# Merging the attention prologue into the Mamba steps of an eight-core Trainium2 kernel

## The chip, the cores and the metric

The kernel runs as one program on the 8 NeuronCores of one Trainium2 chip. The time is the device time of the slowest core in microseconds (us). All arithmetic is fp32. Cores do not talk to each other; a pair of cores shares one image of the batch of four, one core for each half of the result.

## The reference, cut to what matters

```python
# layer 0: non-local block on x (4, 256, 56, 56), n = 3136 positions, c = 128
theta, phi, g = conv1x1(x, w_theta, b_theta), conv1x1(x, w_phi, b_phi), conv1x1(x, w_g, b_g)
attention = (theta.T @ phi) / n
out = conv1x1((attention @ g.T).T, w_rec, b_rec)
x = batchnorm(out) + x
# layer 1: x reinterpreted as sequences of 56 tokens with 256 features
y1 = mamba(x.reshape(b * h, w, c), ...1);  y2 = mamba(x.reshape(b * w, h, c), ...2)
out = einsum('oc,bchw->bohw', cat_conv_w, concat([y1, y2])) + cat_conv_b + x

def mamba(u):                                  # u: (L = 56, 256) per sequence
    x, z = split(u @ in_w.T)                   # 512 + 512
    x = silu(conv_b + causal conv of x, 4 taps per channel)
    dt_raw, Bm, Cm = split(x @ xp_w.T)         # 16 + 16 + 16
    dt = softplus(dt_raw @ dt_w.T + dt_b)
    h = exp(dt * A) * h + (dt * x) * Bm        # 16 states a channel, along the sequence
    y = (sum over states of h * Cm + x * D) * silu(z)
    return y @ out_w.T
```

Because there is no softmax, layer 0 is linear in x once the 256x256 Gram matrix of x is known: the kernel folds it all into one 256x256 matrix K and a constant per channel, and u = K x + constant is the image that layer 1 reads.

## The kernel before, in words

**Prologue** (`prologue`, L95 to L326, a block of its own). ScalarE's queue loads the image twice: `xt`, positions on the partitions, in five parts (L171 to L173), then `xb`, channels on the partitions, in two halves (L174 to L176). SyncE's queue loads `l0` (all weights of layer 0 and an identity matrix) first of all at L147, and after the last half of `xb` the Mamba weights `w[0]`, `w[1]` and `cat_t`. TensorE sums the Gram matrix over 25 blocks of 128 positions (L208, L209), and a chain of small matmuls and copies (L215 to L249, L307 to L322) makes K in two versions `kn[0]`, `kn[1]`, one for each part of the image. Then come 14 pieces ("quarters", L252 to L262): for each half of the output channels (128) and each of 7 chunks of 448 positions two matmuls of 128x448. ScalarE adds the constant (L191) into one of four buffers, and SyncE stores it to `u_image` in DRAM (L164). At the end ScalarE makes exp(A_log) (L195), VectorE negates it (L326), and the block ends: every engine waits there for the others.

**Steps** (`mambas`, L395 to L1078). A second block follows. There are 16 steps, 8 tiles for each of the two Mambas. A tile is 7 sequences (T = 392 tokens); flattened, that is 392 x 256 numbers, which are exactly 32 channels of `u_image` (32 x 3136). A step has 32 slots: 4 channel blocks of 128 times 8 pairs of states. For each slot GpSimd makes `dbx` = dt\*x\*B (L1051), ScalarE two decays exp(dt\*A) into PSUM (L820), VectorE two scans (L980), and one of VectorE (L988), GpSimd (L1059) or ScalarE (L800) multiplies by C; TensorE sums (L722, L712). The dictionary `SCHEDULE` fixes by hand at which slot of TensorE and of ScalarE each small job of the next tile stands ("front" items x0 to x3, convolutions c0 to c3, xp, dt0 to dt3, r0; tokens t0, t1). The jobs share three PSUM banks in the fixed order of `number`: a job waits until ScalarE has emptied the bank of the job three before it.

**Before the first slot** of step 0 the front of tile 0 is made with nothing beside it (PRELUDE, L453; L728 to L733 on TensorE, L907 to L918 on ScalarE): turn the tokens (L690, L898), per block an input projection (L576, L837) and a convolution as four matmuls with diagonal taps (L589, L839), one Silu over all four blocks (L863), x_proj (L597, L828 to L830), four dt projections (L606, L842), one Softplus over all four blocks (L870), an Exp table load (L871), the tokens of tile 1, and `cut` (L851), which waits for GpSimd's `make_dtx` (L1042). VectorE builds the tap matrices and skip matrices (L993, L998).

**SyncE's queue in the steps.** `spread_bc(t)` (L501 to L517) stores the rows of B and C to DRAM and loads them back broadcast over 128 partitions: eight loads of B (392 KB each) and eight of C (256 KB each), where the C loads stand five behind the B loads (C_BEHIND). Each load of a later step waits until GpSimd or VectorE has finished with the old rows; in step 0 there is nothing to wait for but the queue. `load_tokens(t)` (L499) and `store(t)` (L522) stand between them. SyncE issues in program order.

`weigher(n)` says who multiplies by C: GpSimd in slots 2, 3, 6, 11, 14, 17, 20, 27. The rings are short: `dbx` has 4 buffers, so GpSimd may be four slots ahead of the scans; PSUM holds the states of two slots, so decays of slot n wait for the weighing of slot n - 2.

## Time and profile before

| | us |
|---|---|
| median of 3 runs | 1362.27 |
| lowest, highest | 1347.36, 1402.98 |
| profiled execution, its own time | 1339.7 |
| its span on the slowest core (core 2) | 1337.9 |
| prologue block, to the first instruction of the steps | 61.9 |
| first decay of step 0 | 101.65 |
| end of C's row on ScalarE; first broadcast load | 90.6; 92.56 |
| GpSimd's first product of step 0 | 99.39 |
| GpSimd's first product of step 1 | 179.07 |

### The profile page before, as it was taken

Reading aid. Unit: us, or ns where it says so; the run is one execution under the profiler, and the core shown is the slowest. Engines: PE = TensorE matmul, PEld = TensorE weight load, DVE = VectorE, ACT = ScalarE, POOL = GpSimd, SP = SyncE. Lnnn points to the kernel's source line nnn. Section 1 sums busy time; section 2 is a strip of 40 time slices with the busy share of each in tenths; the row PEclk is TensorE's granted clock in tenths of the full one; section 3 lists DMA queues with packets and bytes.
Section 4 is the critical chain, followed back from the end, with each engine's and each line's share of the span. In section 5 each row is a group of like instructions: output and inputs, shape, how many; then the busy total and the mean of one; then the engine's idle time right before and its main releaser. Section 6 shows DMA issues by size and latency. Waiting matters only on the chain.

```text
span 1337.9 us, 16137 instructions; the slowest of 8 cores (1315.9 to 1337.9 us)
## 1 busy us (share of the span) xinstructions
PE 1076.7 (80%) x4611; PEld 737.7 (55%) x4611; DVE 1124.0 (84%) x1764; ACT 1017.8 (76%) x2054; POOL 1130.6 (85%) x677
## 2 busy tenths in 40 slices
PE   7878678687878787887978797988889898697575
PEld 5435455555556565655555564655566565455453
DVE  1207798999999898989898997999999797989992
ACT  0346888888887979889787978888886877878770
POOL 0009899999999999999999898999999798999990
PEclk9988789898979999798989898898978677988778
DMA  8725070706133250507042350906254160704202
GB/s 260 239 92 128 17 157 0 181 1 155 26 99 83 60 122 31 150 1 180 1 129 52 84 112 21 165 9 148 47 107 89 44 144 0 159 18 121 54 16 90
DMA packets 73354, 120.19 MB, mean 90 GB/s; under 512 B 6705, under 2 KB 54706, under 8 KB 73010
## 3 DMA queue, kind: packets, MB, share of 16 engines
q1 hardware_dynamic: 72002, 112.66, 35.4%
q10 hardware_dynamic: 1264, 6.50, 1.6%
q8 instruction: 37, 0.61, 0.2%
q14 instruction: 51, 0.42, 0.1%
HBM read 109.23 MB, written 9.90 MB: 89 GB/s over the span
## 4 chain that ended last, share of the span: by engine, by line
PE 23%; ACT 19%; DVE 19%; POOL 16%; issue 12%; DMA 4%; SPq 0%; POOLq 0%; DVEq 0%; ACTq 0%
POOL dbx L1051 14%; DVE mamba_ps L980 9%; DVE hs L980 6%; PE mamba_ps L589 6%; ACT mamba_ps L820 5%; PE mamba_ps L722 5%; DVE hc L988 4%; ACT hc L800 3%; DMA c_all<-bc_scratch 3%; PE mamba_ps L576 3%; POOL hc L1059 2%; PE mamba_ps L578 2%; ACT hc L788 2%; ACT L871 1%; ACT L870 1%
## 5 line engine op out<-in xcount | busy, mean ns | idle before, releaser
L1051 POOL TENSOR_TENSOR dbx<-dtx,b_all 128x774 f32<-128x774 f32 x512 | 926.2, 1839 | 70.9 <-DVE hs L980 64.3
L980 DVE TENSOR_TENSOR_SCAN mamba_ps<-mamba_ps,dbx 128x387 f32<-128x387 f32 x768 | 690.2, 950 | 37.2 <-ACT mamba_ps L820 37.1
L820 ACT ACTIVATE mamba_ps<-dt,w 128x387 f32<-128x387 f32 x1024 | 559.9, 587 | 102.9 <-DVE hc L988 96.7
L722 PE MATMUL mamba_ps<-ident,hc 128*128 128x128 f32 x1728 | 276.2, 301 | 59.1 <-ACT ytr L883 36.2
L980 DVE TENSOR_TENSOR_SCAN hs<-mamba_ps,dbx 128x387 f32<-128x387 f32 x256 | 229.9, 944 | 86.8 <-ACT mamba_ps L820 86.7
L722 PEld LDWEIGHTS mamba_ps<-ident,hc 128*128 128x128 f32 x1728 | 224.7, 155 | 125.5 <-ACT ytr L883 45.2
L988 DVE TENSOR_TENSOR hc<-mamba_ps,c_all 128x256 f32<-128x256 f32 x608 | 223.3, 408 | 10.1 <-DMA c_all<-bc_scratch 10.1
L589 PE MATMUL mamba_ps<-x,taps 128*128 128x392 f32 (+3 forms) x512 | 183.0, 502 | 4.6 <-ACT x L837 4.6
L1059 POOL TENSOR_TENSOR hc<-hs,c_all 128x512 f32<-128x512 f32 x128 | 159.4, 1245 | 1.6 <-DMA c_all<-bc_scratch 1.6
L589 PEld LDWEIGHTS mamba_ps<-x,taps 128*128 128x128 f32 x512 | 97.4, 198 | 64.2 <-issue 11.3
L576 PE MATMUL mamba_ps<-u,w 128*128 128x392 f32 x256 | 104.4, 545 | 31.7 <-ACT x L837 26.8
L712 PE MATMUL mamba_ps<-hc,ident 128*128 128x256 f32 x320 | 101.0, 455 | 27.7 <-ACT ytr L883 24.4
L623 PE MATMUL mamba_ps<-ident,hc 128*128 128x128 f32 x320 | 65.2, 339 | 54.5 <-ACT hc L788 54.5
L712 PEld LDWEIGHTS mamba_ps<-hc,ident 128*128 128x128 f32 x320 | 71.1, 230 | 58.0 <-ACT ytr L883 30.6
L800 ACT ACTIVATE hc<-mamba_ps,c_turned 128x128 f32<-128x128 f32 x320 | 88.9, 372 | 15.6 <-PE mamba_ps L623 15.6
L597 PE MATMUL mamba_ps<-x,w 128*48 128x392 f32 x128 | 63.2, 654 | 45.6 <-ACT x L863 45.6
L1042 POOL TENSOR_TENSOR dtx<-dt,x 128x784 f32<-128x784 f32 x32 | 59.6, 1862 | 37.4 <-ACT dt L870 37.4
L576 PEld LDWEIGHTS mamba_ps<-u,w 128*128 128x128 f32 x256 | 48.9, 206 | 62.7 <-ACT x L837 30.6
L623 PEld LDWEIGHTS mamba_ps<-ident,hc 128*128 128x128 f32 x320 | 44.4, 170 | 69.2 <-ACT hc L788 68.8
L788 ACT COPY hc<-mamba_ps 128x512 f32<-128x512 f32 x80 | 47.1, 589 | 39.3 <-DVE mamba_ps L980 39.3
L578 PE MATMUL mamba_ps<-u,w 128*128 128x256 f32 x256 | 69.5, 406 | 2.7 <-DVE sz L965 2.7
L648 PE MATMUL mamba_ps<-w,sz 128*128 128x256 f32 x256 | 66.4, 418 | 0.5 <-DVE sz L965 0.5
(120 smaller groups left out, 955.9 us busy)
## 6 DMA issues: line engine op xcount, KB each, us to landing
b_all<-bc_scratch SPq DMA_DIRECT2D x128, 392.0 KB, 5.6
c_all<-bc_scratch SPq DMA_DIRECT2D x128, 256.0 KB, 9.6
utok<-u_image SPq DMA_DIRECT2D x16, 392.0 KB
y_scratch<-ytok SPq DMA_DIRECT2D x16, 256.0 KB, 2.1
w<-in_w SPq DMA_DIRECT2D x2, 1932.0 KB, 10.7
u_image<-uo SPq DMA_DIRECT2D x14, 224.0 KB, 2.3
xt<-in_xt ACTq DMA_DIRECT2D x3, 642.5 KB, 12.3
xb<-in_x ACTq DMA_DIRECT2D x1, 1792.0 KB, 20.9
```

The source lines that it names most:

```text
L576: ins = nc.tensor.matmul(b[:, 0:T], win(scan_of(t), k, c0), u[t % 2][:, k * T:(k + 1) * T], start=(k == 0), stop=(k == 1))
L578: ins = nc.tensor.matmul(b[:, 0:NEEDED], win(scan_of(t), k, c0), view(u[t % 2], k * T, NEED), start=(k == 0), stop=(k == 1))
L589: ins = nc.tensor.matmul(seqs(b[:, 0:T])[:, :, back:SEQ], taps[:, k:k + 128], seqs(blk(x[t % 2], j))[:, :, 0:SEQ - back], start=(back == 0 ...
L623: ins = nc.tensor.matmul(b[:, k * 128:(k + 1) * 128], hc[n % HC_RING][:, k * 128:(k + 1) * 128], ident[:, :], start=(k == 0), stop=(k == 2 ...
L712: ins = nc.tensor.matmul(y_ps[:, 0:NEEDED], ident[:, :], hc[n % HC_RING][:, e * NEEDED:(e + 1) * NEEDED], start=(g == 0 and e == 0), stop= ...
L722: ins = nc.tensor.matmul(y_ps[:, c * 128:(c + 1) * 128], hc[n % HC_RING][:, e * NEEDED + c * 128:e * NEEDED + (c + 1) * 128], ident[:, :], ...
L800: ins = nc.scalar.activation(hc[n % HC_RING][:, k:k + 128], b[:, k:k + 128], ACT.Copy, scale=c_turned[t % 2][:, col:col + 1])
L820: nc.scalar.activation(ps[:, state(n, e):state(n, e) + LIVE], blk(dt[t % 2], j)[:, 0:LIVE], ACT.Exp, scale=w[scan_of(t)][:, c:c + 1]).then ...
L980: nc.vector.tensor_tensor_scan(dst, h, dbx[n % BX_RING][:, e * T:e * T + LIVE], 0.0, ALU.mult, ALU.add).then_inc(scan_done, 1)
L988: nc.vector.tensor_tensor(view(hc[n % HC_RING], e * NEEDED, [[1, NEEDED]]), view(ps, state(n, e), NEED), view(c_all, (2 * g + e) * NEEDED, ...
L1051: nc.gpsimd.tensor_tensor(view(dbx[n % BX_RING], 0, live), view(dtx, j * T, [[0, 2], [1, LIVE]]), view(b_all, 2 * g * T, live), ALU.mult). ...
L1059: nc.gpsimd.tensor_tensor(hc[n % HC_RING][:, :], view(hs[(so_far("pool", n) - 1) % HS_RING], 0, states), view(c_all, 2 * g * NEEDED, packe ...
```

## The change

1. **One block.** `prologue` and `mambas` become one function `program`; there is no point between them where all engines wait for each other. Buffers of the prologue overlie those of the steps (`xt` on `c_all`, `x[1]`, `dt[1]`; `l0` and its neighbours on `b_all`; `xb` on a buffer `late` that later holds `part` and `src`).
2. **Loads.** `xt` comes in seven parts, of 1, 2, 3, 4, 5, 6 and 4 blocks. `l0` is issued only when the second part of `xt` has landed. `w[0]` is loaded after `xb`; `w[1]` and `cat_t` only after the tokens of tile 1 have been asked for. The load of `part` moves from the start of step 0 to step 4.
3. **The image in 15 rounds** instead of 14 pieces. A round is one PSUM bank. Rounds 0 to 3 make channels 0 to 31 and 32 to 63, with 3 or 4 chunks of positions side by side in groups of 32 columns of TensorE (output partitions 0, 32, 64, 96). Rounds 4 to 10 are 128 channels of one chunk, rounds 11 to 14 64 channels of one or two chunks. Rounds 0 to 4 stand before the front of tile 0; rounds 5 and 6 (p0, p1) behind it; the others (g0 to g4, f0, f1) have slots in step 0, and the last one in step 1. Each round from 4 on has one of two buffers (`spare` and `skip[1]`), so it waits for the store of the round two before it.
4. **Constants** per round layout: four instead of two small matmuls in each version of K, on rows repeated by two copies on VectorE and two on ScalarE.
5. **The front of tile 0** (`FIRST_FRONT`): x0, x1, x2, x3 stand one after the other; VectorE convolves blocks 0 to 2 (`first_conv`), TensorE only block 3. Silu goes block by block, x_proj's four matmuls each wait for their block, Softplus goes block by block straight from PSUM. The tables are loaded ahead by hand. The tokens of tile 1, r0 and rounds 5, 6 are taken by ScalarE behind the decays of slots 0 and 1.
6. **SyncE in step 0**: the row of B is stored as soon as it is there, B's loads do not wait for C's row, and C's loads stand one behind B's loads instead of five. Stores of rounds 5 to 9 stand behind all sixteen loads.

```diff
-XT_PARTS = (0, 4, 9, 14, 19, XT_BLOCKS)
+XT_PARTS = (0, 1, 3, 6, 10, 15, 21, XT_BLOCKS)
+GROUPS = (64, 192, 0, 32)
+ROUNDS = [(32, c0, chunks) for c0 in (0, 32) for chunks in ((0, 1, 2), (3, 4, 5, 6))]
+ROUNDS += [(128, 64, (i,)) for i in range(7)]
+ROUNDS += [(64, 192, chunks) for chunks in ((0, 1), (2,), (3, 4), (5, 6))]
+QUICK, FREE_BANKS = 4, 5
+ROUND_OF = {(0, name): FREE_BANKS + i for i, name in enumerate(("p0", "p1", "g0", "g1", "g2", "g3", "g4", "f0", "f1"))}
+ROUND_OF[1, "f0"] = len(ROUNDS) - 1
...
 SCHEDULE = {
+    ... "g0": (1, 2) ... "g1": (6, 7) ... "g2": (11, 12) ... "g3": (16, 17) ... "g4": (20, 21) ...
...
+FIRST_FRONT = ("x0", "x1", "x2", "x3", "c3", "xp", "dt0", "dt1", "dt2", "dt3")
...
+        spare = sb("spare", IMG)
+        held = lambda r: sz[r // 2][:, r % 2 * IMG:(r % 2 + 1) * IMG] if r < QUICK else (spare if (r - QUICK) % 2 == 0 else skip[1])[:, 0:IMG]
...
-        PRELUDE = [(0, n) for n in TURN + FRONT] + [(1, n) for n in TURN]
+        PRELUDE = [(0, n) for n in TURN + FIRST_FRONT + ("r0",)] + [(1, n) for n in TURN] + [(0, "p0"), (0, "p1")]
...
+                def store_round(r):
+                    m, c0, chunks = ROUNDS[r]
+                    wait_round_taken(sp, r)
+                    dst = u_img[c0:c0 + m, chunks[0] * IMG:(chunks[0] + len(chunks)) * IMG].rearrange("c (h n) -> h c n", h=len(chunks))
+                    stored = quick_stored[r // 2] if r < QUICK else u_stored[(r - QUICK) % 2]
+                    sp.dma_start(dst, held(r)[0:m * len(chunks), :]).then_inc(stored, 16)
...
+                sp.wait_ge(x_ready[1], 16)
+                sp.dma_start(w[0][:, :], a["w1"]).then_inc(w_in[0], 16)
+                store_round(0)
+                store_round(1)
+                load_tokens(0)
+                for r in range(2, FREE_BANKS):
+                    store_round(r)
                 load_tokens(1)
...
                 for t in range(STEPS):
                     if first(t):
+                        store_rows(t)
                         spread_bc(t)
+                        for name in ("p0", "p1", "g0", "g1", "g2"):
+                            store_round(ROUND_OF[t, name])
+
+                        store_rows(t + 1)
+                        store_round(ROUND_OF[t, "g3"])
+                        load_tokens(t + 2)
+                        store_round(ROUND_OF[t, "g4"])
+                        spread_bc(t + 1)
+                        continue
...
+                def image_round(b, r):
+                    m, c0, chunks = ROUNDS[r]
+                    for k in range(2):
+                        for h, i in enumerate(chunks):
+                            ins = nc.tensor.matmul(b[h * m:(h + 1) * m, 0:IMG], kn[version_of(r)][:, k * CH + c0:k * CH + c0 + m],
+                                                   xb[:, k * NPOS + i * IMG:k * NPOS + (i + 1) * IMG], start=(k == 0), stop=(k == 1))
+                    ins.then_inc(round_made if r < FREE_BANKS else work_ready, 1)
...
+                def take_round(r):
+                    m, c0, chunks = ROUNDS[r]
...
+                    if r >= QUICK:
+                        upto(act, u_stored[(r - QUICK) % 2], 16 * ((r - QUICK) // 2))
+                    col = version_of(r) * len(GROUPS) + GROUPS.index(c0)
+                    signal = round_taken if r < FREE_BANKS else work_free[Item(*ITEM_OF[r]).slot]
+                    nc.scalar.activation(held(r)[0:parts, :], b[0:parts, 0:IMG], ACT.Identity, bias=kc[0:parts, col:col + 1]).then_inc(signal, 1)
...
+                take_tokens(0, 0)
+                take_tokens(0, 1)
+                for j in range(DB):
+                    take_front(0, f"x{j}")
+                    if j == 2:
+                        first_silu_x(0)
+                for j in range(1, DB):
+                    first_silu_x(j)
+                nc.scalar.preload_act_table_set(SOFTPLUS_SET)
+                take_front(0, "xp")
+                for j in range(DB):
+                    first_softplus(j)
+                nc.scalar.preload_act_table_set(EXP_SET)
+                cut(0, 0)
...
                     for n in range(SLOTS):
                         decays(SLOTS * t + n)
+                        if first(t) and n == 0:
+                            take_front(0, "r0")
+                            take_tokens(1, 0)
+                            take_tokens(1, 1)
+                            take_round(ROUND_OF[0, "p0"])
+                        if first(t) and n == 1:
+                            take_round(ROUND_OF[0, "p1"])
...
+                def first_conv(j):
+                    it = Item(0, f"x{j}")
+                    dve.wait_ge(work_free[it.slot], it.freed())
+                    tap = lambda back: w[0][:, W_CW + j * DCONV + DCONV - 1 - back:W_CW + j * DCONV + DCONV - back]
+                    nc.vector.tensor_scalar(blk(dt[0], j), blk(x[0], j), tap(0), w[0][:, W_CB + j:W_CB + j + 1], ALU.mult, ALU.add).then_inc(conv_made, 1)
+                    for back in range(1, DCONV):
+                        dve.wait_ge(conv_made, DCONV * j + back)
+                        h = seqs(blk(dt[0], j))[:, :, back:SEQ]
+                        nc.vector.scalar_tensor_tensor(h, seqs(blk(x[0], j))[:, :, 0:SEQ - back], tap(back), h, ALU.mult, ALU.add).then_inc(conv_made, 1)
```

## Rows read from the trace of the kernel before

**Rows 1.** Busy time in stretches: step 0 and step 1.
```profile
99.00:179.00 80.00, 56.58 (x216) 37.58 (x217) 62.87 (x94) 61.07 (x121) 70.59 (x42) 0.78 0.40 90
179.00:252.00 73.00, 57.02 (x270) 38.78 (x269) 68.72 (x107) 61.62 (x125) 70.39 (x43) 0.94 0.36 83
```
Its columns: stretch, length; busy us (count) of PE, PEld, DVE, ACT and POOL in this order; granted clock; share of the DMA engines; GB/s.

**Rows 2.** The same view: from x_proj's rows of tile 0 to the first decays.
```profile
90.60:101.65 11.05, 6.58 (x19) 3.54 (x19) 0.00 (x0) 7.71 (x14) 2.18 (x2) 0.57 0.51 169
```

**Rows 3.** Timeline, prologue: first and last Gram block, constants, the image.
```profile
8.96 1.22 PE L208 MATMUL pro_ps<-xt 128*128 128x257 f32 x2 [8.96 <-DMA xt<-in_xt]
...
27.93 0.60 PE L208 MATMUL pro_ps<-xt 128*128 128x257 f32 x2
...
35.70 0.50 PE L249 MATMUL pro_ps<-l,r_sb 128*128 128x1 f32 x4
...
37.38 21.29 PE L260 MATMUL pro_ps<-xb,kn 128*128 128x448 f32 x56
```

**Rows 4.** Timeline of ScalarE: the take of a piece, the first Silu.
```profile
39.17 0.63 ACT L191 ACTIVATE uo<-pro_ps,kn 128x448 f32<-128x448 f32 x1 [4.11 <-PE pro_ps L260]
...
82.54 1.28 ACT L863 ACT_TABLE_LOAD   x1
83.83 1.51 ACT L863 ACTIVATE x<-x 128x1568 f32<-128x1568 f32 x1
```

**Rows 5.** Timeline of TensorE, the front of tile 0.
```profile
73.98 2.79 PE L576 MATMUL mamba_ps<-u,w 128*128 128x392 f32 x8
76.61 5.29 PE L589 MATMUL mamba_ps<-x,taps 128*128 128x392 f32 x16
85.40 4.44 PE L597 MATMUL mamba_ps<-x,w 128*48 128x392 f32 x8 [3.50 <-ACT x L863]
...
91.17 4.72 PE L606 MATMUL mamba_ps<-rows,w 17*128 17x392 f32 x8 [0.19 <-ACT rows L830]
```

**Rows 6.** Timeline of VectorE: first scans of step 0; a 448-column sum at the end.
```profile
103.24 1.83 DVE L980 TENSOR_TENSOR_SCAN mamba_ps<-mamba_ps,dbx 128x387 f32<-128x387 f32 x2 [36.02 <-ACT mamba_ps L820]
109.03 0.76 DVE L988 TENSOR_TENSOR hc<-mamba_ps,c_all 128x256 f32<-128x256 f32 x2 [3.97 <-DMA c_all<-bc_scratch]
...
117.72 0.76 DVE L988 TENSOR_TENSOR hc<-mamba_ps,c_all 128x256 f32<-128x256 f32 x2 [1.07 <-DMA c_all<-bc_scratch]
...
1326.33 0.62 DVE L1035 TENSOR_TENSOR part<-mamba_ps,part 128x448 f32<-128x448 f32 x1 [15.97 <-PE mamba_ps L773]
```

**Rows 7.** Timeline of SyncE's queue: broadcast of B and C in step 0.
```profile
92.56 3.31 SPq L511 DMA_DIRECT2D b_all<-bc_scratch  x6
...
99.22 11.92 SPq L517 DMA_DIRECT2D c_all<-bc_scratch  x6
```

**Rows 8.** DMA view of 92 to 126 us: rate in 40 slices; issues, us to landing.
```profile
GB/s 15 41 236 118 229 196 236 303 203 192 262 402 328 110 94 19 91 41 76 201 93 207 402 398 374 130 205 166 180 98 206 165 118 166 118 170 90 34 40 0
...
c_all<-bc_scratch SPq DMA_DIRECT2D x8, 256.0 KB, 15.1
```

**Rows 9.** Timeline of GpSimd: dtx of step 0, dbx of slot 7, dtx of step 1.
```profile
99.39 1.84 POOL L1042 TENSOR_TENSOR dtx<-dt,x 128x784 f32<-128x784 f32 x1 [37.42 <-ACT dt L870]
...
116.42 1.84 POOL L1051 TENSOR_TENSOR dbx<-dtx,b_all 128x774 f32<-128x774 f32 x1
...
179.07 1.85 POOL L1042 TENSOR_TENSOR dtx<-dt,x 128x784 f32<-128x784 f32 x1
```

**Rows 10.** DMA issues of the first 200 us: Mamba weights, image stores.
```profile
w<-in_w SPq DMA_DIRECT2D x2, 1932.0 KB, 10.7
u_image<-uo SPq DMA_DIRECT2D x14, 224.0 KB, 2.3
```

**Rows 11.** The page, costliest groups: GpSimd's products and its weighing.
```profile
L1051 POOL TENSOR_TENSOR dbx<-dtx,b_all 128x774 f32<-128x774 f32 x512 | 926.2, 1839 | 70.9 <-DVE hs L980 64.3
...
L1059 POOL TENSOR_TENSOR hc<-hs,c_all 128x512 f32<-128x512 f32 x128 | 159.4, 1245 | 1.6 <-DMA c_all<-bc_scratch 1.6
```

**Rows 12.** Who waited for whom in step 0: us in total, times, longest.
```profile
POOL dbx L1051 <- DVE hs L980: 7.2, 4, 4.3
```

More of the change, by code:

```diff
@@ new lines, in spread_bc @@
+                def spread_bc(t):
+                    sp.wait_ge(b_stored, 16 * t + 16)
+                    if not first(t):
+                        sp.wait_ge(c_stored, 16 * t + 16)
+                    behind = 1 if first(t) else C_BEHIND
+                    for k in range(GP + behind):
+                        if k < GP:
+                            load_b(t, k)
+                        if k >= behind:
+                            if first(t) and k == behind:
+                                sp.wait_ge(c_stored, 16)
+                            load_c(t, k - behind)
@@ L725, in sums @@
                     ins.then_inc(sums_done, 1)
+                for b in range(XT_BLOCKS):
+                    if b in XT_PARTS:
+                        pe.wait_ge(xt_ready[XT_PARTS.index(b)], 16)
+                    if b == XT_PARTS[5]:
+                        pe.wait_ge(chain, DIAG_MADE)
+                        nc.tensor.matmul(bank(SCALE_BANK), ones, diag, start=True, stop=True).then_inc(made_pe, 1)
+                    ends = {"start": b == 0, "stop": b == XT_BLOCKS - 1}
+                    xt, at = xt_at(b)
+                    g_first = nc.tensor.matmul(bank(G_BANKS[0])[:, 0:XT], xt[:, at:at + 128], xt[:, at:at + XT], **ends)
+                    g_second = nc.tensor.matmul(bank(G_BANKS[1])[:, 0:XT - 128], xt[:, at + 128:at + 256], xt[:, at + 128:at + XT], **ends)
```

600 lines of the change are left out of this document (330 added, 270 removed), and 8 rows, old and new, of the table SCHEDULE.

## The prediction

> **What bounds the kernel now.** I read the busy times by stretch first. In a step GpSimd is busy 70 to 71 us of 73 [rows 1]; by its two main groups a step costs it 32 x 1.84 + 8 x 1.245, and with two dtx of 1.84 that is 72.5 us [rows 9, 11]. VectorE has 69, TensorE 57 to 61. So the steps are GpSimd's, and nothing here makes its work less. A microsecond can be won only where GpSimd stands still: before its dtx at 99.39, and in step 0, which lasts 79.7 us (99.39 to 179.07) against 73 to 74 later [rows 1, 9]. All of the change lies there. Then I read the timelines engine by engine up to that dtx. The Gram blocks follow each other on TensorE without a gap, the image's 56 passes of 0.38 us too; the front of tile 0 is a chain that goes back and forth between TensorE and ScalarE [rows 2 to 5].
>
> **Gram blocks.** TensorE waits until 8.96 for a part of four blocks that shares the engines with 832 KB of l0. The first part is now one block, alone. A store of similar size lands 2.3 us after issue [rows 10], and the issue is at 0.7, so I put the start at 3.5 to 4. The last block ended at 28.4 after 25 blocks [rows 3]: 4 slow ones of 1.25 us, the rest at 0.65. The same 19.4 us from 3.5 end at 22.8: **-5.6** (-3 if l0, issued later, delays the scale matrix in front of block 15; -6.5 at best). The total bytes ahead of the second half of xb are unchanged; that half is there at 28.7, before its use at 37.
>
> **Constants.** Four instead of two per version; two matmuls are 4 records and 0.5 to 0.6 us [rows 3], and the image cannot begin before those of version 1 are through, as they now stand ahead of it: the first round starts 10.3 us after the Gram's end, not 9.0: **+1.3** (0.5 to 2). The copies of rows lie beside the K matmuls. Start of round 0: 33.1 instead of 37.4.
>
> **Rounds 0 to 4.** They are 6, 8, 6, 8 and 2 matmuls, 60 passes in all. No row shows matmuls in different column groups at once, so I bound it: one after the other, 60 x 0.376 = 22.6 us; wholly side by side, 4 rounds of 4 passes plus 4, 20 x 0.376 = 7.5 us. Each matmul is two passes on the same columns, and these follow each other in order; then only the second pass of one and the first of the next overlap, 7 + 9 + 7 + 9 + 4 = 36 passes, **13.5 us**, my value. TensorE would then be ready for tokens at 46.6. The tokens' own way: rounds 0 and 1 made at 39.1, ScalarE 0.8 [rows 4], store 0.4 + 2.3 [rows 10], load 0.4 + some 3 (392 KB against the store's 224): 46.1. So S, the turning of tokens, is 46.6 (43 to 56) instead of 61.9: the sum so far is **-15.3** (-19 to -6). w1, asked for at 28.7 when xb is in, takes at most 10.7 [rows 10] and has landed by 39.4; the tap matrices (16 x 0.2 us) are built behind it in that time.
> The Trainium skill ("TensorE: Matmul & The Clock Gate", section "Measured speedup vs the span model") gives 2.38 times for three column tiles. By it rounds 0 to 3 would take about 9 us with round 4, and the tokens' way would set S at about 44; no row here shows a packed fp32 matmul of two passes.
>
> **Front of tile 0.** Before, from S to the dtx, 37.5 us. Now: tokens 2.0; four projections at 1.32 (two were 2.63 at full clock, row at 73.98) end at S + 7.3; copy; the one convolution left on TensorE, 2.6, ends at S + 10.7. Three convolutions, 7.8 us, are gone from TensorE [rows 5]. VectorE's are 1 + 3 instructions of about 390 columns; a sum of 448 took 0.62, a scan of 387 0.92 [rows 6], so 2.3 us a block (3.3 at most) and three are done at S + 10.9, the same moment. The last block's Silu is done at S + 12.2, the last quarter of x_proj (1.1 of 4.44) at S + 13, the Softplus table is in by S + 13.4, B's row at S + 13.6: before it was S + 28.4. What went is 1.28 + 1.51 for table and Silu, three quarters of x_proj, and the waits between [rows 4, 5]. dt projections as before, 1.18 each at the half clock of that stretch [rows 2, 5]; Softplus follows each by 0.5, and dtx needs only the first two: S + 17.6. **-19.9** (-22 to -15). Decays begin at S + 21.6, behind the fourth Softplus and a table of 1.28; GpSimd has a lead of four slots and does not feel that.
>
> **Step 0: B and C rows.** The first load is asked for at S + 15.4. Before, six B and one C (2608 KB) had landed at 109.03, 16.5 us after 92.56, and eight B and five C (4416 KB) at 117.7 [rows 6, 7]: about 1.5 us plus 1 us for 185 KB. VectorE waited 4.0 + 1.1 us for C there, with GpSimd's ring full. With C one behind B, C's first row is there at S + 22.6 and these waits go; but B's last pair now stands behind six C loads, 4672 KB, and lands at S + 42.4. GpSimd would like it at S + 34.6 (dbx of slot 7 was 17.0 us after dtx, 116.42 against 99.39 [rows 9]). That alone is +8.
>
> **Step 0: a new wait.** ScalarE's take of g0 (round 7) stands at slot 2 and uses the buffer of p0 (round 5), so it waits until p0 is stored. That store stands in SyncE's program order behind all sixteen broadcasts. Before, the queue took the last of these only at 111.2, 18.6 us after the first, and bytes moved until about 124.3, C loads taking 15.1 us to land [rows 7, 8]. So the store is issued at about S + 35 and lands between S + 37 (if it overtook) and S + 46.5 (in order). I take S + 46.5. The Trainium skill ("DMA: Bandwidth & Descriptors", section "Queues, rings and completion order") says that each engine consumes a ring's descriptors in order; by it the store is behind the C rows, too. ScalarE gets to g0 at about S + 31. Behind it on ScalarE stand the decays of slot 3 and all else; VectorE stops after scan 2, GpSimd after dbx 6, TensorE without banks. Decays at S + 47.2, scan 3 done at S + 49.5, dbx of slot 7 at S + 49.6, 32 us after dtx and not 17: **+15** (+8 at the early end, where B's rows bound; +17 at most). It holds the 8 for B, they don't add.
>
> **Step 0: more work.** Rounds 5 to 13 are 44 passes, 16.5 us at full clock, 33 at half, on a TensorE busy 56.6 us of 80 at a granted clock of 0.78 [rows 1], and nine takes of 0.63 on ScalarE (61 of 80 busy). Most lies in TensorE's gaps; g2 and g3 stand just ahead of z2 and dt2, on which Silu and Softplus of tile 1 wait, and GpSimd already lost 7.2 us in step 0 to late scans [rows 12]. One round each, 1.5 us: **+3** (0 to +15). Tokens of tile 2 are asked for at slot 17 and due at 21: 9 us for about 6. w2 and cat_t (3 MB) load while the front runs; the load of part moves to step 4, where SyncE has slack: nothing.
>
> **Sum.** -15.3 - 19.9 + 15 + 3 = **-17.2**. The profiled execution took 1339.7 (span 1337.9); it becomes 1322.5. The median of the runs is 1362.3, 22.6 above it, as the steps scatter with the granted clock; against the median the forecast is **1345**.
>
> **Rivals.**
> (1) *No store wait that matters.* The store lands early, B's rows come at the pace of before, step 0 costs +3 only, or the column groups run wholly side by side as well: -15.3 - 19.9 + 3 = -32, **1330**. For it: one load was faster than 185 KB/us in single slices (402 GB/s [rows 8]). Against: program order, and sixteen loads that took 31 us to move.
> (2) *Column groups give nothing.* S = 56 instead of 46.6, the rest as forecast: -8, **1354**. For it: each pass has its own weight load. Against: the skill's figure above.
> (3) *TensorE becomes the bound of step 0*, the case that ends slower. Column groups give nothing, the clock stays at half after the long wait, the 44 passes cost 33 us: 56.6 + 33 = 90 us busy, and with the 15 us in which ScalarE frees no bank step 0 lasts some 105 to 112. It decides once TensorE's part passes 94.4 us, the 79.7 plus the forecast's 15 lost to waiting. Step 0 +30, wait included, +12 where Silu and Softplus come late: -6 - 20 + 42 = +16, **1378**. For it: clock 0.78 in step 0. Against: packed rounds keep the clock up, and 23 us of gaps exist.
>
> **Chances.** Forecast 0.50, (1) 0.24, (2) 0.15, (3) 0.08, other 0.03. Two per cent, which is about what a measurement of this kernel can tell from no change, is 27 us. (1) is mostly past it, 0.22, and an overlap a little better than mine with a shorter wait adds 0.05: faster 0.27. Slower by 27 needs (3) at its worst: 0.04. The rest, 0.69, lies within. The range takes the terms' ends, -38 to +11, and the scatter of the median (1347 to 1403), cut to 8 in 10: 1318 to 1366.
>
> **What would show it.** First Gram block by 4 us; the first turning of tokens at 44 to 48 (56: rival 2); first dtx at 62 to 66; on ScalarE a wait of 10 us or more for a u_image store ahead of the decays of slot 3, with GpSimd idle behind dbx of slot 6 (none: rival 1); step 0 between 92 and 100 us, later steps 73 as now. The forecast is wrong if the wait isn't there, or if step 0 is over 105 us with TensorE busy through it.

## The result, and the profile after

The changed kernel takes **1358.9 us** (median of 21 runs, 1339.5 to 1404.8), the kernel before 1363.1 (21 runs, 1331.0 to 1403.0). The ratio is **1.0106, 95% interval 1.0060 to 1.0152**; it comes from the undisturbed executions alone, which is why it can lie above one while the two medians, taken over all runs, do not. So the change costs about 1%: less than the 2% that I named as the bound, but not nothing. I had forecast a gain of 1.3%. The median lies inside my range of 1318 to 1366, but that range was drawn for the scatter of the runs; the direction was wrong. Both profiled executions say the same: the spans' mean over eight cores is 1345.3 after and 1327.2 before.

I read the columns of GpSimd first, in every core: when the tokens are turned, when the first dtx starts, when dbx of slot 7 starts, how long each step lasts from dtx to dtx. Means over the eight cores, in us, each start taken from the timelines:

| kernel | round 0 | tokens turned | first dtx | dbx 7 after dtx | step 0 | step 1 | step 4 |
|---|---|---|---|---|---|---|---|
| before | 37.7 | 62.6 | 99.0 | 17.8 | 77.6 | 74.0 | 75.1 |
| after | 36.4 | 50.5 | 71.3 | 30.2 | 102.7 | 79.8 | 81.0 |
| own buffers | 37.8 | 52.6 | 73.5 | 26.9 | 88.5 | 76.5 | 80.0 |
| small work on ScalarE | 37.3 | 51.3 | 70.8 | 32.7 | 99.6 | 73.7 | 75.4 |
| split stores | 37.8 | 49.3 | 69.5 | 31.3 | 100.8 | 77.6 | 79.7 |
| half rounds | 38.1 | 53.0 | 74.6 | 30.6 | 99.8 | 77.3 | 80.3 |
| late weights | 38.0 | 52.4 | 73.2 | 32.1 | 102.3 | 78.9 | 80.5 |
| own buffers, C behind | 37.5 | 51.8 | 71.7 | 23.0 | 88.3 | 78.3 | 80.2 |
| all mends | 37.2 | 48.4 | 68.1 | 22.2 | 86.9 | 73.8 | 76.8 |
| all mends, again | 37.1 | 48.1 | 67.4 | 21.6 | 86.1 | 73.8 | 76.3 |
| all mends, half rounds | 37.8 | 49.1 | 69.2 | 21.7 | 86.0 | 74.3 | 74.4 |

The first two rows hold the part of the loss that I can place: the first dtx comes 27.7 us earlier, step 0 takes 25.1 longer, steps 1 and 4 take 5.8 and 5.9 longer. That is +9.1, within the +8 to +20 of the ratio's interval. The two spans' means differ by 18.1. The other 9.1 lie in the rest of the span, 4.4 of them in step 3. That rest is 1010.5 us here and 1001.4 before, but 998.6 to 1007.0 in the six kernels of the table with one or two edits, so I don't count it to the change.

Stretches of step 0, step 1 and step 4 of core 0, with the columns of [rows 1], and a stretch inside step 0:

```profile
71.40:176.00 104.60, 77.63 (x267) 46.19 (x265) 63.47 (x94) 66.23 (x131) 71.01 (x42) 0.71 0.38 96
176.00:258.40 82.40, 73.08 (x289) 48.72 (x288) 73.00 (x108) 63.37 (x129) 70.79 (x43) 0.76 0.34 78
412.20:494.50 82.30, 70.69 (x271) 48.23 (x270) 73.52 (x111) 62.25 (x126) 70.72 (x44) 0.73 0.39 96
84.00:101.00 17.00, 4.23 (x11) 2.01 (x9) 2.05 (x3) 0.68 (x2) 10.22 (x6) 0.67 0.88 242
```

GpSimd has the same 71 us of work in each step, as in [rows 1]; the steps around it have grown. From 25 us behind the dtx to the end of step 0, TensorE was granted a clock of 0.69 to 0.73 in all eight cores of this profile and was busy 63 us; in the kernel before it was 0.80 to 0.89 and 37 us. In the last stretch above ScalarE works 0.68 us of 17, VectorE 2, TensorE 4. ScalarE's timeline, with its waits in brackets, names what it waits for, and SyncE's queue shows where that stands:

```profile
82.50 1.10 ACT L827 ACTIVATE banks<-dt,w 128x387 f32<-128x387 f32 x2
100.32 0.63 ACT L896 ACTIVATE skip<-banks,kc 128x448 f32<-128x448 f32 x1 [16.72 <-DMA u_image<-skip]
```
```profile
84.81 3.15 SPq L390 DMA_DIRECT2D c_all<-bc_scratch  x2
88.01 2.06 SPq L353 DMA_DIRECT2D u_image<-skip  x1
90.12 2.08 SPq L353 DMA_DIRECT2D u_image<-spare  x1
```

This is the wait that I forecast: g0's take stands behind the store of p0, and that store behind the last broadcasts. It lasts 16.7 us here and 9.0 to 16.7 over the cores. It ends at 100.3, which is 28.9 us after the dtx, where the forecast had it; that it fits to the tenth is luck, as over the cores it ends 22.8 to 28.9 us after (mean 26.5). GpSimd's timeline shows B's rows first, then the wait:

```profile
71.39 1.85 POOL L1221 TENSOR_TENSOR dtx<-dt,x 128x784 f32<-128x784 f32 x1 [70.54 <-ACT dt L914]
78.11 1.82 POOL L1230 TENSOR_TENSOR dbx<-dtx,b_all 128x774 f32<-128x774 f32 x1 [4.88 <-DMA b_all<-bc_scratch]
...
96.01 1.81 POOL L1230 TENSOR_TENSOR dbx<-dtx,b_all 128x774 f32<-128x774 f32 x1 [1.58 <-DMA b_all<-bc_scratch]
...
104.04 1.82 POOL L1230 TENSOR_TENSOR dbx<-dtx,b_all 128x774 f32<-128x774 f32 x1 [5.04 <-DVE hs L1071]
...
176.08 1.85 POOL L1221 TENSOR_TENSOR dtx<-dt,x 128x784 f32<-128x784 f32 x1
```

The rows of TensorE that answer to [rows 3, 5]: first Gram block, scale matrix, last Gram block, round 0, round 4, the tokens, tile 0:

```profile
3.31 1.22 PE L673 MATMUL banks<-c_all 128*128 128x257 f32 x2 [3.31 <-DMA c_all<-in_xt]
...
19.27 1.10 PE L670 MATMUL banks<-b_all 128*128 128x512 f32 x2 [2.58 <-DVE b_all L1134]
...
26.55 0.38 PE L674 MATMUL banks<-dt 128*128 128x129 f32 x2
...
36.52 1.33 PE L594 MATMUL banks<-late,ytok 128*32 128x448 f32 x9
...
42.66 1.77 PE L594 MATMUL banks<-late,ytok 128*128 128x448 f32 x4
51.13 1.54 PE L627 MATMUL banks<-ident,utok 98*128 98x98 f32 x8 [6.70 <-DMA utok<-u_image]
53.33 8.37 PE L496 MATMUL banks<-u,w 128*128 128x392 f32 x16 [0.67 <-ACT u L946]
```

Two more rows answer to [rows 11, 12]: the page's group of dbx, where GpSimd's idle time ahead of it has grown from 70.9 to 118.8 us, and the waits of step 0 with the stall's share among them:

```profile
L1230 POOL TENSOR_TENSOR dbx<-dtx,b_all 128x774 f32<-128x774 f32 x512 | 926.2, 1837 | 118.8 <-DVE hs L1071 93.5
```
```profile
POOL dbx L1230 <- DVE hs L1071: 15.8, 5, 5.7
POOL dbx L1230 <- DMA b_all<-bc_scratch: 11.9, 6, 4.9
```

And what I had not looked for at all, in VectorE's timeline of steps 1 and 4, with GpSimd's products beside it:

```profile
194.50 3.90 DVE L1105 TENSOR_SCALAR w<-w 128x64 f32<-128x64 f32 x1
...
430.43 4.66 DVE L1089 TENSOR_SCALAR skip<-ident,w 128x128 f32<-128x128 f32 x4
```
```profile
194.73 3.62 POOL L1230 TENSOR_TENSOR dbx<-dtx,b_all 128x774 f32<-128x774 f32 x2
...
430.78 3.64 POOL L1230 TENSOR_TENSOR dbx<-dtx,b_all 128x774 f32<-128x774 f32 x2
```

The negation of 128 x 64 values takes 0.20 us in the prologue and 3.90 here. It begins just ahead of two products of GpSimd and ends with them (198.40 against 198.35); in step 4 the first of the four did the same, and the other three took 0.28 each. It isn't so in every core. In five the negation took 3.7 to 4.1 us, in core 5 it took 1.6 and in cores 4 and 7 it took 0.3, also beside a busy GpSimd. Core 4, VectorE and then GpSimd:

```profile
190.29 0.30 DVE L1105 TENSOR_SCALAR w<-w 128x64 f32<-128x64 f32 x1
```
```profile
189.29 1.26 POOL L1238 TENSOR_TENSOR hc<-hs,c_all 128x512 f32<-128x512 f32 x1
190.48 3.66 POOL L1230 TENSOR_TENSOR dbx<-dtx,b_all 128x774 f32<-128x774 f32 x2
```

There it ended where one instruction of GpSimd ended and the next began.

### The profile page after: what moved, and what is told of

It is laid out like the page before. It is cut to its first block, busy times and chain, and to the rows that moved or that the text cites. A ratio compares the mean times of both kernels' runs of the same rounds, so it can differ in the third digit from the quotient of the medians.

```text
span 1356.7 us, 16226 instructions; the slowest of 8 cores (1329.2 to 1356.7 us)
## 1 busy us (share of the span) xinstructions
PE 1109.8 (82%) x4651; PEld 751.0 (55%) x4651; DVE 1139.2 (84%) x1777; ACT 1014.3 (75%) x2055; POOL 1130.9 (83%) x677
## 4 chain that ended last, share of the span: by engine, by line
PE 25%; DVE 20%; ACT 19%; POOL 16%; issue 13%; DMA 4%; SPq 1%; POOLq 0%; DVEq 0%; ACTq 0%
POOL dbx L1230 13%; DVE banks L1071 9%; DVE hs L1071 6%; PE banks L659 5%; ACT banks L827 5%; PE banks L509 4%; DVE hc L1079 4%; ACT hc L806 3%; PE banks L531 3%; PE banks L498 2%; POOL hc L1238 2%; PE banks L496 2%; ACT hc L794 2%; PE banks L522 2%; ACT L882 1%
## 5 line engine op out<-in xcount | busy, mean ns | idle before, releaser
L1230 POOL TENSOR_TENSOR dbx<-dtx,b_all 128x774 f32<-128x774 f32 x512 | 926.2, 1837 | 118.8 <-DVE hs L1071 93.5
L1071 DVE TENSOR_TENSOR_SCAN banks<-banks,dbx 128x387 f32<-128x387 f32 x768 | 690.5, 951 | 26.1 <-ACT banks L827 25.9
L827 ACT ACTIVATE banks<-dt,w 128x387 f32<-128x387 f32 x1024 | 558.8, 585 | 97.9 <-DVE hc L1079 84.2
L1071 DVE TENSOR_TENSOR_SCAN hs<-banks,dbx 128x387 f32<-128x387 f32 x256 | 230.2, 945 | 120.7 <-ACT banks L827 118.6
L659 PE MATMUL banks<-ident,hc 128*128 128x128 f32 x1728 | 281.6, 305 | 52.8 <-ACT ytr L926 29.9
L659 PEld LDWEIGHTS banks<-ident,hc 128*128 128x128 f32 x1728 | 228.0, 157 | 125.7 <-ACT ytr L926 39.7
L1079 DVE TENSOR_TENSOR hc<-banks,c_all 128x256 f32<-128x256 f32 x608 | 223.8, 410 | 0.0
L509 PE MATMUL banks<-x,taps 128*128 128x392 f32 x488 | 183.2, 522 | 4.4 <-ACT x L846 4.2
L509 PEld LDWEIGHTS banks<-x,taps 128*128 128x128 f32 x488 | 96.3, 205 | 63.8 <-issue 26.9
L496 PE MATMUL banks<-u,w 128*128 128x392 f32 x256 | 104.4, 547 | 23.1 <-ACT x L846 22.4
L548 PE MATMUL banks<-ident,hc 128*128 128x128 f32 x320 | 68.8, 354 | 65.9 <-ACT hc L794 50.0
L1221 POOL TENSOR_TENSOR dtx<-dt,x 128x784 f32<-128x784 f32 x32 | 59.5, 1861 | 70.5 <-ACT dt L914 70.5
L649 PE MATMUL banks<-hc,ident 128*128 128x256 f32 x320 | 100.4, 453 | 20.3 <-ACT ytr L926 17.7
L522 PE MATMUL banks<-x,w 128*48 128x392 f32 x128 | 64.8, 668 | 41.7 <-ACT x L874 41.7
L548 PEld LDWEIGHTS banks<-ident,hc 128*128 128x128 f32 x320 | 47.1, 178 | 81.2 <-ACT hc L794 64.4
L794 ACT COPY hc<-banks 128x512 f32<-128x512 f32 x80 | 47.0, 587 | 38.1 <-DVE banks L1071 38.1
## 6 DMA issues: line engine op xcount, KB each, us to landing
late<-in_x ACTq DMA_DIRECT2D x1, 1344.0 KB, 21.7
```

Source lines behind the costliest of these rows:

```text
L496: ins = nc.tensor.matmul(b[:, 0:T], win(scan_of(t), k, c0), u[t % 2][:, k * T:(k + 1) * T], start=(k == 0), stop=(k == 1))
L509: ins = nc.tensor.matmul(seqs(b[:, 0:T])[:, :, back:SEQ], taps[:, k:k + 128], seqs(blk(x[t % 2], j))[:, :, 0:SEQ - back], start=(back == 0 ...
L548: ins = nc.tensor.matmul(b[:, k * 128:(k + 1) * 128], hc[n % HC_RING][:, k * 128:(k + 1) * 128], ident[:, :], start=(k == 0), stop=(k == 2 ...
L649: ins = nc.tensor.matmul(y_ps[:, 0:NEEDED], ident[:, :], hc[n % HC_RING][:, e * NEEDED:(e + 1) * NEEDED], start=(g == 0 and e == 0), stop= ...
L659: ins = nc.tensor.matmul(y_ps[:, c * 128:(c + 1) * 128], hc[n % HC_RING][:, e * NEEDED + c * 128:e * NEEDED + (c + 1) * 128], ident[:, :], ...
L827: nc.scalar.activation(ps[:, state(n, e):state(n, e) + LIVE], blk(dt[t % 2], j)[:, 0:LIVE], ACT.Exp, scale=w[scan_of(t)][:, c:c + 1]).then ...
```

## The experiments

Theory at the outset: the front's gain is paid back by the store wait in step 0 (with a longer rest of the step in its train), and by the two small pieces of work that moved into steps 1 and 4. Rivals were TensorE's additional rounds, and the loads of weights beside the broadcasts. Beside these experiments the kernel before took 1340.3 to 1343.5 us in the median and not 1363.1, so it is the ratios that can be compared with the result, not the times.

**Own buffers.** Rounds 7 and 8 get the buffers of rounds 2 and 3, whose stores are long done.

```
+        own = {QUICK + 3: sz[1][:, 0:IMG], QUICK + 4: sz[1][:, IMG:2 * IMG]}
...
+                    if r in own:
+                        act.wait_ge(quick_stored[1], 32)
-                    if r >= QUICK:
+                    if r >= QUICK and r not in own:
```

> Edit to the changed kernel: rounds 7 and 8 (g0, g1) each get a free buffer (halves of sz[1]) instead of waiting for the store of rounds 5 and 6. Theory A (the store wait ahead of the decays of slot 3 is what lengthens step 0): ScalarE's wait of 9 to 17 us for u_image<-skip is gone; what bounds then is the landing of B's rows, so dbx of slot 7 starts about 24 us after the first dtx, not 32.6, and step 0 lasts 94 to 96 us instead of a mean of 102.7; the ratio falls by about 0.006. Rival B (rows of B or TensorE would have held step 0 back anyway): the wait is gone, but step 0 stays within 3 us of 102.

Step 0 took 88.5 us, 14.2 less (12 to 13.5 between cores of like granted clock, as a table below shows), and the kernel 1337.7 us: ratio to the kernel before 0.9965 (0.9909 to 1.0022). ScalarE takes g0 at once, and GpSimd's slot 7 then waits for B's row and not for a scan (timelines of ScalarE and GpSimd, another core):

```profile
82.83 0.63 ACT L899 ACTIVATE sz<-banks,kc 128x448 f32<-128x448 f32 x1 [1.34 <-PE banks L595]
```
```profile
97.92 1.82 POOL L1233 TENSOR_TENSOR dbx<-dtx,b_all 128x774 f32<-128x774 f32 x1 [0.51 <-DMA b_all<-bc_scratch]
```

Slot 7 came only 3.3 us earlier; the other 11 us lie behind it, where the stretch from dbx of slot 7 to the next dtx went from 72.5 to 61.6. So the store wait cost more than it shows. My reading is that tile 1's front stands while ScalarE stands, and is late at the end of the step; that link was not tried by itself.

**Small work on ScalarE.** The negation and the skip matrices of Mamba 2 go from VectorE to ScalarE, at the same slots; a limit on the values that changes none of them is left out.

```
+                        if t == 1 and n == 5:
+                            nc.scalar.activation(h, h, ACT.Copy, scale=-1.0).then_inc(a_ready, 1)
+                        if t == 4 and n == 5:
+                            for j in range(DB):
+                                ins = nc.scalar.activation(skip[1][:, j * 128:(j + 1) * 128], ident[:, :], ACT.Copy, scale=w[1][:, W_D + j:W_D + j + 1])
```

> Edit to the changed kernel: the two small VectorE jobs among the scans (negating A of Mamba 2, 128x64, in step 1, and its skip matrices, four 128x128, in step 4) go to ScalarE; the minimum with A_TOP of Mamba 2 is left out, which changes no value here. Theory A (such an instruction of VectorE waits for GpSimd's running products and holds up the scans: 3.9 us for an instruction that took 0.20 alone): steps 1 and 4 fall from about 80 and 81 us (mean over cores) to 74 to 76 each, together 9 to 13 us. Rival B (steps 1 and 4 are long for another reason: the load of part in step 4, the late stores in step 1): both stay at 79 to 81.

Steps 1 and 4 took 73.7 and 75.4 us, 6.1 and 5.6 less; the ratio to before is 0.9958 (0.9898 to 1.0018). ScalarE needs no more than VectorE does undisturbed (its groups by line):

```profile
L1016 ACT ACTIVATE skip<-ident,w 128x128 f32<-128x128 f32 x4 | 1.3, 421 | 0.0
...
L1012 ACT ACTIVATE w<-w 128x64 f32<-128x64 f32 x1 | 0.3, 279 | 0.0
```

**One small operation in each step of the kernel before.** To price it by itself, the kernel before gets one VectorE operation of 128 x 128 at slot 5 of each step but the first, its result unused; once its source lies in SBUF, once in PSUM.

```
+                        if not first(t) and n == 5:
+                            dve.wait_ge(scan_done, 2 * q + 2)
+                            nc.vector.tensor_scalar_mul(idle[:, :], ident[:, :], 1.0)
```

> Edit to the kernel before: in each of steps 1 to 15 VectorE runs one more tensor_scalar of 128x128, from SBUF to SBUF, in slot 5 ahead of its weighing; it took 0.28 us when nothing else ran. Theory A (it waits until GpSimd's instructions leave a gap): the instruction takes 2 to 6 us and each such step gets 3 to 6 us longer, 45 to 90 us in all, time 1385 to 1430. Rival B (it only adds its own time): 15 x 0.3, under 5 us in all.

> The same edit to the kernel before, at the same place, but the added tensor_scalar of 128x128 reads PSUM and writes SBUF. Theory A (only an instruction that takes SBUF on both sides in this form has to wait for GpSimd): about 0.3 us each, no step longer by over 1 us, time within 10 us of the kernel before. Rival B (any instruction that writes SBUF among the scans, or the added wait for the scans, breaks the pace): as slow as the run with SBUF.

The tile's own view of each (duration least, median, most in ns):

```profile
L1023 DVE TENSOR_SCALAR idle<-ident x15: 226/4604/4632, 201.2 to 1309.1; 128x128 f32<-128x128 f32 x15
```
```profile
L1023 DVE TENSOR_SCALAR idle<-mamba_ps x15: 291/292/293, 196.9 to 1255.8; 128x128 f32<-128x128 f32 x15
```

From SBUF it mostly takes 4.6 us here (core 0, the slowest) and the kernel 1402.4 in its one run; from PSUM it takes 0.29 in all 120 cases of the eight cores, and the kernel 1356.9 (median of three, the lowest 1345.9), against 1340.3 for the kernel before. The steps of the profiles are the surer witness, since runs scatter by more than 15 times 0.29: the mean of steps 1 to 14 over the eight cores is 74.6 us before, 75.2 with the PSUM form and 77.9 with the SBUF form, 3.3 more for each operation. GpSimd's timeline shows what those 4.6 us are: VectorE's operation starts at 201.16 and ends at 205.76, and GpSimd works without a gap until 205.68, then waits.

```profile
200.87 1.23 POOL L1064 TENSOR_TENSOR hc<-hs,c_all 128x512 f32<-128x512 f32 x1
202.06 3.62 POOL L1056 TENSOR_TENSOR dbx<-dtx,b_all 128x774 f32<-128x774 f32 x2
208.24 1.82 POOL L1056 TENSOR_TENSOR dbx<-dtx,b_all 128x774 f32<-128x774 f32 x1 [2.55 <-DVE hs L981]
```

Here VectorE gets on only when GpSimd has run out of work; and GpSimd runs out because VectorE's scans no longer come. Over the eight cores that happened in 73 of the 120 cases, which took 3.1 to 4.6 us. In the other 47 the operation took 0.2 to 1.3 us and ended with one instruction of GpSimd, though the next one followed at once. A core with most of its cases of this second kind:

```profile
L1023 DVE TENSOR_SCALAR idle<-ident x15: 490/1029/4617, 194.2 to 1272.5; 128x128 f32<-128x128 f32 x15
```

The steps follow it: 79.6 us with a case of the first kind, 75.4 with one of the second. The negation in step 1 does the same in the five edited kernels that leave it on VectorE: 26 cores with 3.9 to 4.1 us had a step 1 of 79.5 us, 4 with 1.6 to 1.7 one of 75.7, and 10 with 0.3 to 0.5 one of 73.8. What decides between the two kinds was not found. The Trainium skill ("SBUF — State Buffer", section "Who interferes with whom") says that the two engines share a pair of ports as an exclusive lock, that operations like tensor_scalar can use it, and that whoever issues first holds it for its whole instruction while the other blocks fully. The 47 cases agree with that; in the 73 VectorE was blocked through two or three instructions of GpSimd and not one.

**Split stores.** Rounds 0 to 3 are stored one chunk of the image at a time (32 rows of 448) in place of one transfer of 3 or 4 chunks.

```
+                        for h, i in enumerate(chunks):
+                            sp.dma_start(u_img[c0:c0 + m, i * IMG:(i + 1) * IMG], held(r)[h * m:(h + 1) * m, :]).then_inc(stored, 16)
```

> Edit to the changed kernel: the stores of rounds 0 to 3 are issued as one DMA for each chunk (32 partitions x 448) instead of one DMA for 3 or 4 chunks. Theory A (the DMA with 3 or 4 as its outermost extent runs on few engines, 80 GB/s at a DMA share of 0.2): the stores land 2 to 4 us after issue instead of 6, the tokens of tile 0 are turned at 47 to 48 us instead of 51.1 and the first dtx comes 3 to 4 us earlier, at 67 to 68. Rival B (the two stores wait behind the load of w1): no change of the turning, 51 us.

In the changed kernel the first store is issued at 38.93 and the load of tokens that waits for both at 46.86, 7.9 us on. Split, it is 4.9 (SyncE's queue; 4.5 to 4.9 over the cores), although seven issues take longer than two:

```profile
42.02 3.66 SPq L355 DMA_DIRECT2D u_image<-sz  x7
46.95 0.33 SPq L372 DMA_DIRECT2D utok<-u_image  x1
```

From round 0 to the tokens it took 11.5 us and not 14.1. The DMA view of the changed kernel between 36 and 56 us says why: in 40 slices the 16 engines are some 20% busy while those stores run, at about 79 GB/s.

```profile
DMA  0000000002212222222110002974336862222111
GB/s 0 0 0 16 0 0 0 0 11 25 29 25 68 79 75 79 79 100 97 75 61 0 0 16 78 213 270 159 120 65 115 272 197 100 79 82 68 57 61 50
```

The Trainium skill ("DMA: Bandwidth & Descriptors", section "Why a DMA increments its semaphore by 16 and not by 1") says that a transfer uses as many engines, up to 16, as divide its slowest dimension. With 3 and 4 chunks outermost that is 3 and 4 of 16, and the trace's digit 2 agrees.

**Half rounds.** This leaves out the second half of the sum over input channels in rounds 7 to 14, so 18 of the 44 passes that the rounds have in step 0.

```
-                    for k in range(2):
+                    for k in range(2 if r < FREE_BANKS + 2 else 1):
```

> Edit to the changed kernel: rounds 7 to 14 leave out the second of the two halves of the sum over input channels, so half of their matmuls; all waits and copies stay. Theory A (after the store wait, step 0 is longer because TensorE has the rounds to do): the stretch from dbx of slot 7 to the end of step 0 falls from 72 us (core 0) to 66 or less, towards the 62.7 of the kernel before. Rival B (it is the takes on ScalarE and the order, not TensorE's time): it stays within 2 us of 72.

The stretch behind slot 7 went from 72.5 to 69.1 us. That is no proof: with every round whole, the runs with late weights, split stores and the small work on ScalarE had 70.2, 69.5 and 66.8. Sorted by the granted clock (table below) the 18 passes are worth about 2 us of the stretch. So TensorE's rounds give a part of it, but not the 6 us or more of my theory.

**Late weights.** Mamba 2's weights and cat_t are loaded behind the broadcasts and not ahead of them.

```
-                sp.dma_start(w[1][:, :], a["w2"]).then_inc(w_in[1], 16)
-                for v in range(VERSIONS):
-                    sp.dma_start(cat_t[v][:, :], a["cat_t"][v]).then_inc(cat_in, 16)
...
                             store_round(ROUND_OF[t, name])
+                        sp.dma_start(w[1][:, :], a["w2"]).then_inc(w_in[1], 16)
```

> Edit to the changed kernel: the loads of w2 and cat_t (3 MB) are issued behind the stores of rounds 5 to 9 in step 0, not ahead of the front of tile 0. Theory A (they share the engines with B's row and its first broadcasts): B's row lands 1.5 us after issue instead of 3.7, GpSimd's first dbx starts 2 us behind its dtx instead of 4.3 (mean over cores), and dbx of slot 7 still starts 30 us behind it, since the store wait holds it. Rival B (the eight cores' broadcasts themselves are slow): first dbx still 4 us or more behind dtx.

The small store of B's and C's rows, which had taken 1.5 to 3.7 us over the cores, took 1.5 in all eight (as it did in the run with split stores, where the weights stood ahead). Nothing came of it: the first dbx followed its dtx by 4.1 us (4.3 before the edit), slot 7 by 32.1, and B's loads landed after 11.1 to 13.8 us in place of 10.1 to 11.9 (the DMA view's last column, over the cores; one core here):

```profile
b_all<-bc_scratch SPq DMA_DIRECT2D x8, 392.0 KB, 11.6
c_all<-bc_scratch SPq DMA_DIRECT2D x8, 256.0 KB, 12.7
bc_scratch<-rows SPq DMA_DIRECT2D x1, 24.5 KB, 1.5
```

So the weights are not what slows the broadcasts. That the broadcasts do it among themselves is what is left, and the next experiment bears on it.

**Own buffers, C behind.** To the own buffers this adds that in step 0 the rows of C are loaded five states behind B's, as in all other steps.

```
-                    behind = 1 if first(t) else C_BEHIND
+                    behind = C_BEHIND
```

> This is the changed kernel with buffers of their own for the first products (as in the run with own buffers: step 0 88.5 us over the cores, last product 26.9 us after the first product of dt and x) and, in step 0 alone, the rows of C loaded five states behind those of B instead of beside them; nothing is left out. Theory A (the loads of C's rows stand ahead of B's in SyncE's queue and hold the last rows of B back): the last of the eight products comes 20 to 24 us after the first product of dt and x, and step 0 takes 82 to 86 us. Rival B (the broadcasts of eight cores together set the pace, whatever their order): 25 to 28 us, and step 0 stays at 87 to 90 us.

Each theory had one of its two numbers: dbx of slot 7 came 23.0 us after the dtx (26.9 with C beside it), and B's loads landed after 7.0 to 10.4 us and not 10.6 to 13.3, so the order in the queue does hold B's last rows back; but step 0 stayed at 88.3 us. What slot 7 gained, the rest of the step gave back (61.6 became 65.2), and the ratio to before is 0.9995 (0.9927 to 1.0063). B's rows were not the last thing that bounds step 0. The cores of this one run show what else goes with it. Core 1 (step 0 of 83.2 us) and core 5 (97.5), from 25 us after the dtx to the next one:

```profile
94.98:153.14 58.16, 48.42 (x205) 30.12 (x204) 49.00 (x75) 48.59 (x95) 50.17 (x31) 0.85 0.25 76
...
99.10:171.64 72.54, 63.36 (x221) 38.50 (x220) 53.99 (x82) 53.57 (x105) 56.09 (x34) 0.71 0.28 76
```

A matmul costs 0.236 us there and 0.287 here, and with the granted clock at 0.71, between the levels of 1.2 and 2.4 GHz, TensorE is busy 63 us of 72.5.

**All mends.** Own buffers, C behind, split stores, late weights and the small work on ScalarE together; nothing is left out but the limit named above.

> Edit to the changed kernel, all together: own buffers for rounds 7 and 8, small jobs on ScalarE, split stores, w2 and cat_t behind the stores, and C's loads five behind B's as before. If the parts add up: first dtx at 67 to 70, step 0 78 to 82 us, later steps 73 to 75; end of step 0 at 147 to 151 instead of 174 (changed kernel) and 177 (before), and steps 1 and 4 each 6 us shorter than in the changed kernel. Ratio to the kernel before 0.975 to 0.985. If the time went mainly into a granted clock that the change lowers in all steps, the ratio stays above 0.995.

It took 1330.8 us (1311.5 to 1341.1) against 1340.3 for the kernel before: **ratio 0.9863 (0.9791 to 0.9935), better than both kernels**. The first dtx came as expected at 68.1; step 0 took 86.9 us, not the 78 to 82 of the expectation. The ratio's interval reaches from -9 to -28 us, which is wide; the spans of the two profiles of this kernel, 1313.6 and 1308.3 us in the mean over the cores against 1327.2, give -14 and -19. From 25 us behind the dtx to the end of step 0 two cores were granted 0.75 and took 90 and 92 us for the step, the six others 0.86 to 0.91 and took 83 to 87.

**What is left of step 0.** The same kernel twice more, once with half rounds as above (with the same work left out) and once as it is.

> This is the kernel with all mends together (step 0 was 86.9 us over its cores, 9 more than the 77.6 of the kernel before), and it leaves out the second half of the sum over input channels in rounds 7 to 14: 16 passes of matmul fewer in step 0 and the rest of it in step 1, 2 to 4 us of TensorE; its output lacks those products. Theory A (what is left of step 0's excess is TensorE's additional rounds): step 0 takes 80 to 84 us over the cores, and on cores at a granted clock of 0.85 and more the last product of slot 7 comes no later while the rest falls from 65 to 61 us or less. Rival B (it is the chain of B's rows, scans and the bank that ScalarE frees, with TensorE waiting for it): step 0 stays at 85 to 88 us.

> The same kernel as the run with all mends, once more on the chip of the run beside it, to show how far step 0 differs between two profiles of one kernel: by noise alone 84 to 89 us over the cores; if it comes under 84, the run beside it can't be read against 86.9. Nothing is left out.

Step 0 took 86.0 us with half rounds, 86.1 without: the rival's number. Sorted by the granted clock from 25 us behind the dtx to the step's end, the cores at 0.82 and more took 82.9 us with half rounds and 84.6 with whole ones, those at 0.74 and less 89.0 and 90.6. So the 18 passes left out are worth 1.6 us at either clock, and the lower clock goes with 6 us. The same sorting works for all profiles, since each core lies clearly in one group:

| step 0; from dbx of slot 7 to its end, us | cores at 0.80 to 0.94 | cores at 0.67 to 0.76 |
|---|---|---|
| before | 77.6; 59.8 (8 cores) | none |
| after, small work, split stores, late weights | 99.4; 66.8 (16) | 103.3; 72.7 (16) |
| half rounds | 95.5; 64.8 (2) | 101.2; 70.6 (6) |
| own buffers | 85.9; 58.3 (4) | 91.0; 64.8 (4) |
| own buffers, C behind | 86.4; 63.5 (6) | 93.8; 70.5 (2) |
| all mends, both profiles | 85.1; 63.1 (12) | 90.7; 69.1 (4) |
| all mends, half rounds | 82.9; 61.5 (4) | 89.0; 67.0 (4) |

The lower group is there only in kernels with the rounds in step 0, and it goes with 4 to 7 us of the step. That the clock is the cause of those and not only their companion was not tried.

## Why the prediction was wrong

The forecast was -17 us; the kernel lost about 9 to 14. Of the 26.3 us between the forecast and the +9.1 of the table, 7.5 are missing from the front's gain, 7.1 were added in step 0, and 11.7 in steps 1 and 4, of which the prediction has nothing. By its steps:

- *Gram blocks and constants*: the start at 3.31 was as forecast, the end was 26.9, not 22.8. The case that I had named as the term's end (-3 if l0 comes late) happened and cost more: 2.58 us of wait for the scale matrix and the block for it. Round 0 starts 1.3 us earlier than before, not 4.3. **Mis-sized by 3 us.**
- *Rounds 0 to 4*: from 36.52 to 44.4 is 7.9 us for 60 passes, nearly my bound for wholly side by side (7.5) and not the 13.5 that I took. The 2.38 times of the Trainium skill ("TensorE: Matmul & The Clock Gate", section "Measured speedup vs the span model") erred to the same side, less: 22.6 to 7.9 is 2.9 times, its four unpacked passes included (and 22.6 by 2.38 is 9.5 us, where I wrote about 9).
- *Turning of tokens*: 50.5, not 46.6, in spite of that, since not TensorE but the tokens' own way set it. I priced the stores of rounds 0 and 1 at 2.7 us from [rows 10], a transfer of about the same bytes but in another shape; they took 7.9. **Mis-sized by 5 us.** Rival 2, column groups that give nothing, is excluded by the row at 36.52.
- *Front of tile 0*: dtx 20.8 us after the tokens, not 17.6. The projections took 8.37 us and not 5.3: behind its 6.7 us of wait, TensorE was granted 0.68 there, and I had priced them at full clock while pricing dt's at half. Together the front gave 27.7 us in place of 35.2.
- *B and C rows, and the store wait*: right in mechanism and place, and up to slot 7 in size. B's last pair landed 20.6 to 26.9 us after the dtx over the cores (mean 24.1), I had said 24.8; dbx of slot 7 came at 30.2, said 32. ScalarE was released 0.6 to 0.7 us behind the landing of C's last rows in every core, so the store was behind all the broadcasts. Own buffers showed that the wait is what holds slot 7 there.
- *Step 0, behind slot 7*: **this step failed.** I let the wait end with slot 7 and gave the rest of the step +3 us for more work. Step 0 grew by 25.1, of which the late slot 7 is 12.4 and the stretch behind it 12.7 (59.8 to 72.5). By the table sorted by clock, the wait's removal takes 8 us out of that stretch (66.8 to 58.3, and 72.7 to 64.8), so that much is the wait's sequel; another 6 go with the low clock that all eight cores of this profile had. (Together that is a little over 12.7, as own buffers' 58.3 lies below the 59.8 of before.) The 18 passes tried are worth about 2 us; at the same rate all 44 would be some 4 to 5, an estimate, so the +3 itself was not far off. Rival 3 had nearly the right length (step 0 at 102.7, just short of its 105 to 112), but TensorE's rounds as its cause are not borne out by the half rounds.
- *Later steps 73 as now*: **this step failed outright**. "The load of part moves to step 4: nothing" was the only thing I said of what moves into later steps. The diff also moves two pieces of VectorE's work, the negation into step 1 and the skip matrices into step 4, and I priced neither. Steps 1 and 4 became 5.8 and 5.9 us longer, and on ScalarE the two pieces cost nothing (73.7 and 75.4 us). Undisturbed they are 0.2 and 1.1 us, and a sum by duration would have said nothing too. Not all of step 1's part is shown to be theirs: in the three cores where the negation took 0.3 to 1.6 us, step 1 was 77.5 to 78.1 us, still 3.9 above the kernel before, at a granted clock of 0.80 to 0.88 against 0.92.

Put together from the table: own buffers give -25.5 + 10.9 + 2.5 + 4.9 = -7 us and were measured at 0.9965, -5; the small work on ScalarE gives -6 and was measured at 0.9958, -6; all mends give -20 and were measured at 0.9863, -18. Own buffers with C behind give -7 by the same sum and were measured at 0.9995, -1 with an interval of -10 to +8. The account closes in each within its interval. Open stays a part of the last 7.5 us of step 0 at the higher clock (85.1 with all mends, 77.6 before): 4.2 are the later slot 7 (22.0 against 17.8), about 2 the 18 passes, and the last 1.3 have no cause shown; the 26 passes that the half rounds still had may be it.

## What to carry to other kernels

An instruction that moves from an idle stretch into a full one is to be priced by what it may have to wait for there, not by its duration alone: 0.2 us became 3.9. A wait on the engine that feeds two tiles was paid twice here, 12 us at its place and 8 behind it, so look past the slot at which it ends. A store takes the time of its shape and of what stands ahead of it in its queue, and a small store that frees a buffer belongs ahead of large loads or on a buffer that nobody waits for.
